# A graph layer and an expert layer in one kernel: messages ahead of the gate's multiplies, chunks of 128 edges

## The diff under test

A chunk holds 128 edges. The 53125 edges then take 416 chunks (the last one padded with edges whose key matches no column), a turn keeps 17 chunks, and the last turn has only its first three groups: its other three windows, gathers and one-hots are gone, and the indices that they would have handed on are written directly. The windows of later turns lie further ahead of their tile, so a buffer of sums spans 287 nodes in place of 280. In a turn, TensorE's `messages` stand between `window(i + 1, 0)` and `gate_logits`, and VectorE's addition of the gate's bias goes to the end of its turn. Edges are loaded as 103 rows of 512 and one of 389 in place of 85 rows of 625. GpSimd's loop over all visits becomes nested loops.

```diff
-CE = 125
-CHUNKS = EDGES // CE
-TC = CHUNKS // TILES
+CE = P
+TC = 17
+CHUNKS = 416
+COLS = TILES * TC
...
-EQ, EJ = 85, CHUNKS // 85
+EQ, EJ = 104, CHUNKS // 104
+ROW = EJ * CE
+FULL_ROWS = EDGES // ROW
+REST = EDGES - FULL_ROWS * ROW
+LAST = GROUPS[HALF][0]
+SWEEP_CHUNKS = (TILES - 1) * TC + LAST
+SWEEP_GROUPS = (TILES - 1) * NG + HALF
+PAD_TYPE = -100000
...
-SPAN = 280
+SPAN = 287
...
+                    sp.wait_ge(pads_set, 3)
                     for hbm, rows in ((dst, e_dst), (etype, e_typ), (src, e_src)):
-                        sp.dma_start(rows, hbm.rearrange("(q e) -> q e", q=EQ)).then_inc(edges_in, 16)
+                        sp.dma_start(rows[0:FULL_ROWS, :], hbm[0:FULL_ROWS * ROW].rearrange("(q e) -> q e", e=ROW)).then_inc(edges_in, 16)
+                        sp.dma_start(rows[FULL_ROWS:EQ, 0:REST], hbm[FULL_ROWS * ROW:].rearrange("(q e) -> q e", q=1)).then_inc(edges_in, 16)
...
-            with pool.Fori(1, visits) as n:
-                gather_turn(n)
+            with pool.Fori(0, tiles_n) as b:
+                with pool.Fori(0, wins_n) as w:
+                    v0 = (b * GEN_W + w) * TILES
+                    with pool.Fori(1, TILES - 1) as i:
+                        gather_turn(v0 + i)
+                    gather_turn(v0 + (TILES - 1), GROUPS[0:HALF])
+                    with pool.If(v0 + TILES < visits):
+                        gather_turn(v0 + TILES)
...
+            for rows, pad in ((e_dst, NODES - 1), (e_typ, PAD_TYPE), (e_src, 0)):
+                v.memset(rows[96:EQ, REST:], pad).then_inc(pads_set, 1)
...
-            def turn(v0, i, b, w, parts=True, norm=True, last=False, then=None):
+            def turn(v0, i, b, w, parts=True, norm=True, then=None, into_last=False):
...
-                    if at == (len(groups) - 1 if last else len(groups) // 2) and norm:
+                    if at == len(groups) - 1 and norm:
                         add_gate_bias(n - 1, norm_tile)
-                        if then and not last:
+                    if at == len(groups) // 2 and then:
                             choose(1, 0, FIRST_PART, then)
...
+            def last_turn(v0, b, w, then):
+                n = v0 + TILES - 2
+                norm_tile = node_tile(TILES - 3, b, single)
+                dve.wait_ge(win_added, (v0 + TILES - 1) * NG + HALF + NG)
+                dve.sem_inc(win_added, HALF)
+                normalize2(n - 1, norm_tile)
+                for c0, c1 in GROUPS[HALF:]:
+                    v.tensor_copy(idx[0:CE, c0:c1], gidx[0:CE, COLS + c0:COLS + c1]).then_inc(idx_ready, 1)
+                add_gate_bias(n - 1, norm_tile)
+                dve.wait_ge(ranks_begun, b * GEN_W + w + 1)
+                dve.sem_inc(stats2_begun, 1)
+                lanes(0, FIRST_PART, then)
+                add_tile(n, node_tile(TILES - 2, b, single))
...
                     def turn(i, at, norm=True):
-                        window(v0, i, 3)
-                        window(v0, i, 4)
-                        window(v0, i, 5)
+                        window(v0, sweep, i, 3)
+                        window(v0, sweep, i, 4)
+                        window(v0, sweep, i, 5)
                         if norm:
                             turn_x2(v0 + i - 2)
-                        window(v0, i + 1, 0)
+                        window(v0, sweep, i + 1, 0)
+                        messages(v0 + i - 1, 1 - at, (v0 + i) * NG + HALF)
                         if norm:
                             gate_logits(v0 + i - 2)
-                        messages(v0 + i - 1, 1 - at, (v0 + i) * NG + HALF)
-                        window(v0, i + 1, 1)
-                        window(v0, i + 1, 2)
+                        window(v0, sweep, i + 1, 1)
+                        window(v0, sweep, i + 1, 2)
...
                     t = TILES - 1
-                    window(v0, t, 3)
-                    window(v0, t, 4)
-                    window(v0, t, 5)
                     pe.wait_ge(choice_step, (b * GEN_W + w) * SWEEP_STEPS + 2 * CHOICE_STEPS)
                     pe.wait_ge(win_added, (v0 + TILES) * NG + RANK_BANK + 1)
                     ranks(0, FIRST_PART).then_inc(ranks_begun, 1)
                     turn_x2(v0 + t - 2)
                     messages(v0 + t - 1, 1, (v0 + t) * NG + HALF)
                     gate_logits(v0 + t - 2)
-                    messages(v0 + t, 0, (v0 + t + 1) * NG, WIN_BANK[NG - 1], between=v0 + t - 1)
+                    pe.wait_ge(moved_on, v0 + (t + 1))
+                    messages(v0 + t, 0, (v0 + t) * NG + HALF, WIN_BANK[NG - 1], between=v0 + t - 1)
```

More of the change, by code:

```diff
@@ L90 @@
 E_STEP = 32
-assert TP * TILES == NODES and CE * CHUNKS == EDGES and TC * TILES == CHUNKS and EQ * EJ == CHUNKS
+assert TP * TILES == NODES and EDGES <= CE * CHUNKS <= CE * SWEEP_CHUNKS and EQ * EJ == CHUNKS and FULL_ROWS == EQ - 1
 assert GROUPS[-1][1] == TC and HALF == GC and SLOT_TILES % 2 == 0
@@ L153, in build @@
         e_src, e_dst, e_typ = (rows4[:, n, :].bitcast(I32) for n in range(3))
-        line = room[0:1, 4 * EJ * CE:4 * EJ * CE + 3 * CHUNKS + 1]
-        lo_line, hi_line = (line[:, n * CHUNKS:(n + 1) * CHUNKS] for n in range(2))
-        first_line = line[:, 2 * CHUNKS:3 * CHUNKS + 1]
+        line = room[0:1, 4 * EJ * CE:4 * EJ * CE + 3 * COLS + 1]
+        lo_line, hi_line = (line[:, n * COLS:(n + 1) * COLS] for n in range(2))
+        first_line = line[:, 2 * COLS:3 * COLS + 1]
         ends = sb("ends", [EQ, 2, EJ])
@@ L167, in build @@
         n_visits = sb("n_visits", [1, 1], I32)
-        gidx = sb("gidx", [P, CHUNKS + TC], I32)
-        key_c = sb("key_c", [P, CHUNKS])
-        drel = sb("drel", [P, CHUNKS])
+        gidx = sb("gidx", [P, COLS + TC], I32)
+        key_c = sb("key_c", [P, COLS])
+        drel = sb("drel", [P, COLS])
         pass0 = sb("pass0", [P, 1])
@@ L270, in build @@
         edges_in = sem("edges_in")
+        pads_set = sem("pads_set")
         w_in = sem("w_in")
@@ L533, in _, with gather_turn @@
             nc.gpsimd.memset(logit[:, :, :], 0.0).then_inc(acc_init, 1)
-            def gather_turn(n):
-                for g, (c0, c1) in enumerate(GROUPS):
+            def gather_turn(n, groups=GROUPS):
+                for g, (c0, c1) in enumerate(groups):
                     pool.wait_ge(idx_ready, n * NG + g + 1)
@@ L549, in _ @@
             visits = pool.value_load(n_visits[0:1, 0:1], min_val=TILES, max_val=TILES * TILES * GEN_W)
-            with pool.Fori(1, visits) as n:
-                gather_turn(n)
+            tiles_n = pool.value_load(n_tiles[0:1, 0:1], min_val=1, max_val=TILES)
+            wins_n = pool.value_load(n_wins[0:1, 0:1], min_val=1, max_val=GEN_W)
+            with pool.Fori(0, tiles_n) as b:
[6 more added lines that the diff above has]
+                        gather_turn(v0 + TILES)
             def split_expert(i, k, used):
@@ L841, in _ @@
             v.memset(first_pass[:, :], 1.0)
+            for rows, pad in ((e_dst, NODES - 1), (e_typ, PAD_TYPE), (e_src, 0)):
+                v.memset(rows[96:EQ, REST:], pad).then_inc(pads_set, 1)
+            for ends_line in (lo_line, hi_line):
+                v.memset(ends_line[:, CHUNKS:], float(NODES - 1))
+            v.memset(gidx[:, CHUNKS:COLS], 0)
+            v.memset(key_c[:, CHUNKS:], float((NODES - 1) * RELS + PAD_TYPE))
             v.memset(idx[:, :], 0)
@@ L898, in edge_keys @@
             def edge_keys():
-                dve.wait_ge(edges_in, 3 * 16)
+                dve.wait_ge(edges_in, 6 * 16)
                 step(v.tensor_copy(dst_f, e_dst))
@@ L925, in _ @@
             v.tensor_copy(idx[0:CE, :], gidx[0:CE, 0:TC]).then_inc(idx_ready, NG)
-            v.tensor_copy(gidx[0:CE, CHUNKS:CHUNKS + TC], gidx[0:CE, 0:TC])
-            step(v.tensor_copy(key_c[0:CE, :].rearrange("p (q j) -> p j q", j=EJ), ps[0:CE, 1, 0:CHUNKS].rearrange(turned, j=EJ)))
+            v.tensor_copy(gidx[0:CE, COLS:COLS + TC], gidx[0:CE, 0:TC])
+            step(v.tensor_copy(key_c[0:CE, 0:CHUNKS].rearrange("p (q j) -> p j q", j=EJ), ps[0:CE, 1, 0:CHUNKS].rearrange(turned, j=EJ)))
             for n, ends_line in enumerate((lo_line, hi_line)):
-                step(v.tensor_copy(ends_line.rearrange("p (q j) -> p j q", j=EJ), ps[0:1, 2 + n, 0:CHUNKS].rearrange(turned, j=EJ)))
+                step(v.tensor_copy(ends_line[:, 0:CHUNKS].rearrange("p (q j) -> p j q", j=EJ), ps[0:1, 2 + n, 0:CHUNKS].rearrange(turned, j=EJ)))
             whole = GROUPS[-1][0]
@@ L944, in _ @@
             step(v.tensor_scalar(even[:, :], far[:, :], 0.5, None, ALU.is_lt))
-            first_t = first_line[:, 0:CHUNKS].rearrange("p (t c) -> p t c", c=TC)
-            v.tensor_copy(first_line[:, CHUNKS:], even[:, :])
+            first_t = first_line[:, 0:COLS].rearrange("p (t c) -> p t c", c=TC)
+            v.tensor_copy(first_line[:, COLS:], even[:, :])
             v.tensor_scalar(first_t[:, :, 0:whole].rearrange("p t (g c) -> p t g c", c=GC),
@@ L963, in _ @@
             dve.wait_ge(first_spread, 1)
```

(58 more changed lines are left out.)

## What the kernel has to compute

```python
def reference(x, src, dst, edge_type, gnn_w, gnn_b, gate_w, gate_b, w1, w2, w3):
    # x: 3125 nodes x 256; 53125 edges, sorted by dst; 8 relations; 16 experts, hidden size 512
    h = einsum('ni,roi->rno', layernorm(x), gnn_w)
    x = x + segment_sum(h[edge_type, src], dst, 3125) + gnn_b
    n = layernorm(x)
    probs = softmax(n @ gate_w + gate_b)          # 16 experts, top 2, their weights normalized to a sum of 1
    return x + sum_over_top2(weight_e * ((silu(n @ w1[e]) * (n @ w2[e])) @ w3[e]))
```

## Baseline

| | |
|---|---|
| time, median of 3 runs | 1167.33 us (1163.54 to 1172.95) |
| the profiled execution, its own time | 1165.5 us |
| span of the profile | 1163.8 us |
| TensorE, multiplies busy | 823.8 us (71%) |
| VectorE busy | 519.9 us (45%) |
| ScalarE busy | 262.6 us (23%) |
| GpSimd busy | 657.2 us (56%) |
| 425 gathers of edges' rows (L541) | 405.2 us on GpSimd, 953 ns each |

### Its profile

How to read it: one execution, slowest core, us unless ns; L and a number is a source line. 1 busy time by engine, 2 the same in 40 slices (tenths; PEclk the granted TensorE clock), 3 DMA queues, 4 the chain that set the end, 5 groups by cost and what they waited for, 6 DMA issues and landing times.

```text
span 1163.8 us, 18175 instructions
## 1 busy us (share of the span) xinstructions
PE 823.8 (71%) x4527; PEld 666.4 (57%) x4528; DVE 519.9 (45%) x1480; ACT 262.6 (23%) x390; POOL 657.2 (56%) x614
## 2 busy tenths in 40 slices
PE   1356686677777758767577778476998989888761
PEld 1244464565665546555455557355887778776650
DVE  6754343344444344343333446875333334332227
ACT  5501111111221111111111122311322223221113
POOL 1366655656665665655655653056558675786442
PEclk9985788787888868968788889768998999997885
DMA  9434433333344322332322321345445553553325
GB/s 217 139 87 120 120 113 113 110 115 115 119 120 123 89 88 79 90 99 78 89 67 86 110 77 53 131 159 195 145 154 187 185 194 135 177 161 97 97 84 158
DMA packets 91426, 141.83 MB, mean 122 GB/s; under 512 B 13143, under 2 KB 65835, under 8 KB 91402
## 3 DMA queue, kind: packets, MB, share of 16 engines
q0 software_dynamic: 25680, 70.16, 20.9%
q1 hardware_dynamic: 48800, 56.26, 15.2%
q10 hardware_dynamic: 16922, 15.15, 4.1%
HBM read 108.59 MB, written 32.93 MB: 122 GB/s over the span
## 4 chain that ended last, share of the span: by engine, by line
PE 42%; another core or an unknown queue 17%; issue 16%; DVE 12%; DVEq 4%; ACT 3%; DMA 3%; ACTq 1%; SPq 0%; POOLq 0%
PE ps L1426 14%; PE ps L1565 10%; PE ps L1414 7%; PE ps L1547 6%; DVE hot L981 3%; PE ps L1573 2%; DVE store L999 2%; ACT store L699 1%; DMA acc<-in_x 1%; PE ps L1456 1%; DVEq L999 1%; DVE ps L1348 1%; PE ps L1531 1%; DVE stat L1016 1%
## 5 line engine op out<-in xcount | busy, mean ns | idle before, releaser
L541 POOL DMA_INDIRECT got<-x_tab,idx x425 | 405.2, 953 | 303.3 <-DVE idx L1001 155.2
L1414 PE MATMUL ps<-hot,got 125*128 125x256 f16 x1700 | 239.9, 299 | 89.9 <-issue 59.4
L1414 PEld LDWEIGHTS ps<-hot,got 125*128 125x128 f16 x1700 | 177.8, 106 | 149.7 <-issue 108.8
L1426 PE MATMUL ps<-part,store 128*128 128x256 f32 x800 | 227.9, 444 | 32.1 <-issue 30.7
L999 DVE TENSOR_TENSOR store<-store,ps 128x512 f32 x150 | 102.9, 686 | 323.6 <-remote 129.9
L1426 PEld LDWEIGHTS ps<-part,store 128*128 128x128 f32 x800 | 179.0, 228 | 70.6 <-issue 41.4
L1565 PE MATMUL ps<-part,operands 128*128 x696 | 190.7, 426 | 5.6 <-issue 3.6
L1565 PEld LDWEIGHTS ps<-part,operands 128*128 128x128 f32 x696 | 136.9, 203 | 36.9 <-issue 7.6
L981 DVE TENSOR_SCALAR hot<-key_row,pass,drel 125x256 f16<-125x256 f16 x425 | 127.7, 357 | 44.7 <-issue 44.2
L1547 PE MATMUL ps<-part,operands 128*128 x696 | 104.5, 303 | 35.4 <-DVE operands L1287 35.4
L1547 PEld LDWEIGHTS ps<-part,operands 128*128 128x128 f32 x696 | 93.0, 203 | 38.0 <-issue 37.9
(11 more groups left out here) (229 smaller groups left out, 636.2 us busy)
## 6 DMA issues: line engine op xcount, KB each, us to landing
store<-in_L_ffn_w SPq DMA_DIRECT2D x48, 512.0 KB
y_tab<-ffn SPq DMA_DIRECT2D x9, 896.0 KB
y_tab<-ffn ACTq DMA_DIRECT2D x58, 128.0 KB
xs_tab<-x_sb SPq DMA_DIRECT2D x14, 512.0 KB
ffn<-xs_tab ACTq DMA_DIRECT2D x55, 128.0 KB
got<-x_tab,idx POOLq DMA_INDIRECT x425
acc<-in_x SPq DMA_DIRECT2D x5, 560.0 KB
x_tab<-got SPq DMA_DIRECT2D x5, 560.0 KB
```

Of the source, the lines that this page charges most:

```text
L541: nc.gpsimd.indirect_dma_start(got[:, c, :], None, x_tab, bass.IndirectOffsetOnAxis(ap=idx[:, c:c + 1], axis=0)).then_inc(gathered[c], 16)
L1414: last = mm(ps[:, WIN_BANK[g], k * KEYS:(k + 1) * KEYS], got[0:CE, c, a * DIM + k * P:a * DIM + (k + 1) * P], hot[0:CE, g % HOT, c - c0, : ...
L1426: last = mm(ps[:, bank, 0:DIM], sums[:, at, k, r, 0:P], wT[:, k, r * DIM:(r + 1) * DIM], start=(r == 0 and k == 0), stop=(r == RELS - 1 an ...
```

## On the chip

Slower: a run takes 1.4% more time than it did.

The changed kernel took 1184.29 us (median of 10 runs, 1179.92 to 1188.11) beside 1169.31 us (1159.75 to 1177.1) for the kernel before: a ratio of 1.0135, 95% interval 1.0097 to 1.0173. A kernel's executions scatter, so the ratios and intervals in this document leave out those that are over 1.5% above the fastest of the same kernel, while medians and ranges are of all. The profiled execution took 1186.84 us, with a span of 1185.1 us. TensorE was busy for 817.7 us (823.8 before), and there were 417 gathers of 951 ns (425 of 953 ns before).

The account below looks back on a forecast made before the run. The prediction took TensorE's stream of windows, messages and gate as the longest part of a 26.5 us turn. Its terms, -22 - 3.5 + 2.4 + 4 = -19 us, gave 1148 us, range 1120 to 1170.

Parts of the forecast that it names:

- the padded load: Start of the kernel: loading the padded edges was counted as nothing.
- a third of TensorE's 65.4 us of idle time before the gate's multiplies: Node sweep: the messages' 32 multiplies fill the wait for ScalarE's late copy; a third won, minus 22 us.
- the wait of 8.49 us: TensorE before the gate's multiplies: longest single wait, laid to ScalarE's late copy of the turned rows.
- The rival that I had priced: Sweep: gathers or spells set the pace, no wait won; 1170 us, up to 1180; slower overall had chance 0.08.
- the three windows that go: End of the sweep: without them the last but one tile's messages begin earlier, saving about 3.5 us.
- ScalarE's copy of the sums: Each turn: larger SPAN lengthens the 2.26 us copy by about 0.1 us, 24 times, costing 2.4 us.
- the chunk of 128: Other turns than the last: saves no gather, since a turn keeps 17 chunks.
- The bias at the end of a turn: Each turn: the gate's bias, 0.17 us, now stands ahead of the normalization, costing about 4 us with its issue.

## Review

### Why the prediction was wrong

**The load of the edges, the main cause.** I forecast 1148 us and counted the padded load as nothing. The change made 103 full rows out of 85, and a DMA of 103 rows kept about one of the 16 DMA engines busy: a busy share of 0.07 and 25 to 27 GB/s from 8 to 20 us, against 0.79 to 1.04 and about 185 GB/s before. The issues behind it on the sync engine's queue took 18.9 us, the loads of x behind those came late, and the first window of the sweep began at 74.23 us in place of 58.92. These 15.3 us are as much as the 15.0 us by which the kernel became slower. Two changes show that the row count is the cause of the late start: the kernel before with its 85 rows loaded as 83 and 2, and nothing else changed, started its first window at 74.52 us and took 1.0144 times as long as with them in one load; the changed kernel with its 103 rows loaded as 96 and 7 started it at 53.75 us and took 1173.46 us, beside 1195.05 us for the changed kernel as it was. The wait for the padding, which I would have suspected first, costs nothing that shows: the loads start at 2.73 us with it and at 2.74 us without.

The Trainium skill's page "DMA: Bandwidth & Descriptors", in the section "Why a DMA increments its semaphore by 16 and not by 1", says that a DMA runs on the largest number of engines, up to 16, that divides the size of the slowest dimension (of those larger than 1) of both its source and its destination. The traces agree: 103 and 83 have no such divisor but 1, and both showed a share of one engine, 0.06 to 0.07; 96 has 16, and the share from 8 to 14 us, loads of x included, was 1.08. By the page the old 85 rows had 5 engines, an estimate that no row here counts. The load as 96 and 7 did start the sweep 4.7 us earlier than the kernel before beside it (53.75 against 58.43 us), which would fit, but the two kernels differ in more than that load. I had the row counts in the diff and did not ask what they do to a DMA, though the kernel's own loads of x are split in that way, their 125 rows as 112 and 13 (`SPREAD`).

**The order of the turns.** I expected a third of TensorE's 65.4 us of idle time before the gate's multiplies to be won, 22 us, and laid the whole wait to ScalarE's late copy of the turned rows. Only 32.4 us of it ended with that copy; 32.8 us are idle time in which TensorE waited for nothing that the profile shows, and so is the wait of 8.49 us that I gave as the example. In the traces of the result nothing was won: the idle time before the gate fell by 43.1 us, and that before windows, messages and turning grew by 45.7 us, 30.1 of it such unexplained idle time before windows and messages and 15.5 the wait of the turning for VectorE's normalized rows; 21 turns took 563.73 us before and 563.63 us after. The rival that I had priced, in which nothing of the wait comes back, is what happened there.

In two later sets of runs, on two different chips, it was otherwise: with the order alone changed in the kernel before, the ratio was 0.9775 (0.9721 to 0.9829) and 0.9808 (0.9749 to 0.9868). The kernel before was slower there, and its gate waited longer: three traces of the old order (the third with the edges loaded as 83 and 2 rows) have 65.4, 99.1 and 125.9 us of idle time before the gate, with turns of 26.84, 27.64 and 28.16 us, and what differs is the wait for ScalarE's copy (32.4, 66.1 and 89.3 us; the rest is 32.8, 33.0 and 36.6). In the traces of the new order that copy holds the gate for 0.5 us, and a turn takes 26.84 us in the runs of the result and 27.24 and 27.38 us in the later ones. So the step was wrong as a fixed third: much of the gain is given back before windows, messages and turning, and in these traces more is won the longer the gate had waited for the copy. What sets the unexplained idle time, and why the copy comes later in some sets, stays open; neither was tried, and the order was not run alone in the set of the result.

With the order worth about 2% and the load costing 15.9 us of the start (74.37 against 58.43 us), the changed kernel as a whole was level with the kernel before in the last set of runs (1.0006, interval 0.9972 to 1.0039). The slowdown of 1.35% is the load's cost in runs whose traces show nothing won by the order.

**The end of the sweep.** I expected 3.5 us from the three windows that go (the rows that I read give 3.8). The last but one tile's messages did begin earlier, 18.4 us after the turning of tile 21's rows in place of 24.2, but they ran for 9.58 us in place of 7.07, and a new wait came behind them: in the last turn the gate's bias was added ahead of the ranks' lanes, so VectorE idled for 10.39 us, did the lanes late, and TensorE waited 4.81 us for the tile's sum. The last turning came 45.7 us after that of tile 21 in place of 42.6. With the bias put behind the sum, and the rows loaded as 96 and 7 in both, that wait fell to 0.48 us and the kernel took 1165.06 us in place of 1171.1. So this one line cost the 4.3 us of the wait; the rest of the 6 us is not placed by the traces. I read the bias's move in the ordinary turns and did not follow it into the last one.

**What held.** ScalarE's copy of the sums grew from 2260 to 2370 ns, 2.6 us over 24 turns, where I had said 2.4; the chunk of 128 left a gather at 951 ns (953 before) and saved only the eight of the last turn. The bias at the end of a turn, for which I had set 4 us, can't be told apart: the idle time before the turning grew from 11.1 to 23.7 us, nearly all of it a wait for the normalized rows, but the turn as a whole did not.

### What to carry to other kernels

When a change alters the number of rows of a load, look at whether the counts divide over the DMA engines, and split one that does not (96 and 7 for 103); here one badly divided load also held up the loads that were queued behind it. When a wait is to be filled, price the waits that come after it too, and test the reordering by itself on more than one chip: here the traces of one set show nothing won by it, and by itself it was worth 2% in two others. After a change of order, follow the same line into the peeled first and last turns, where its place can be the wrong one.

### What the runs showed that I had not expected

The same kernel before took 1169.31 us in the runs of the result and about 1204 us in the two later sets, 3% apart. The kernels with the new order were steadier: the changed kernel's runs spread over 8.2 us in the result and 13.2 us in the last set (10 and 12 runs), those of the kernel before over 17.4 and 27.8 us (10 runs each).

The issue of a load of 1.5 KB held the queue for 8.19 us when the load ahead of it ran at the share of one DMA engine. In the kernel before, the six loads of x took the same queue 13.42 us to issue, and with the edges as 96 and 7 rows 4.66 us. So the 85 rows of the kernel before may have been a quiet cost as well, up to about 5 us of the start; no run splits those 85 rows evenly, so this is argued and not shown.
